# Two attention layers on eight cores: five additions into x go from VectorE to ScalarE and GpSimd

## The chip, the cores and the metric

The kernel runs on the 8 cores of one Trainium2 chip. Every core takes one image of the batch and does all of the work for it; the cores exchange nothing. The metric is device time in microseconds (us) of the slowest core, one launch.

## What is computed

x has 8 images of 512 channels by 32x32 = 1024 pixels, fp32. Two layers follow each other; layer 0 begins with a group norm (32 groups), layer 1 has none. Cut to what matters, for one image:

```python
def layer(x, w_qkv, w_proj, ...):           # x: 512 channels, 1024 pixels
    xn = group_norm(x) if first else x
    q, k, v = split(w_qkv @ xn + b_qkv)     # 8 heads of 64 channels
    for each head h:
        s = (q[h] * scale).T @ k[h]         # 1024 x 1024 scores
        a[h] = softmax(s) @ v[h]
    out = w_proj @ concat(a) + b_proj + x   # layer 0: times 2 ** -0.5
```

## The kernel before

**Tiling.** x stands in SBUF as `acc` (128 partitions, 4 channel blocks, 1024 pixels) and the projection's results are added into it in place. The 8 heads are 4 pairs p = 0..3. A layer has 32 steps (`STEPS`); step s handles pair s // 8 and 128 query pixels, and makes two units, 2s and 2s+1, one for each head: a tile of 128 x 1024 scores.

**The path of a unit.** TensorE writes the scores to one of three two-bank PSUM slots (`scores`, L343; it waits until the exponentials have freed the slot, L339). VectorE takes the row maxima (`maxima`, L575). ScalarE takes the exponentials and row sums (`exps`, L453). VectorE inverts the sums (`inverse`, L580), GpSimd scales the rows (`scale_probs`, L772), VectorE transposes 32x32 blocks (`turn`, L591). Four units make a quarter of a pair; the SP queue then moves its blocks into place with 16 DMAs (`shuffle`, L264), once the buffer `pt` is free (`pt_used`, counted up by ScalarE's `keep_o`, L477). The last quarter of a layer is turned by TensorE instead (`turn_unit`, L359) and copied out half by ScalarE and half by VectorE (`keep_turned`, L486 and L612).

**Attention output and projection.** For every quarter TensorE multiplies by v (`attend`, L374, key `("pv", p, quarter)`). ScalarE takes the result out (`keep_o`, L478 and L479), GpSimd makes the rest of its split (`rest_o`, L788), and TensorE then projects it in two parts (`project_out`, L389, key `("proj", p, quarter, part)`). Each part is a 128 x 512 tile in one of two PSUM banks, `ps_small`, which the groups take in turn; a group starts when the one before in its bank has been taken out (`small_free`). VectorE takes every projection part out and adds it into `acc` in one instruction (`add_projection`, L601).

**The order of the work** is written out by hand. TensorE runs the scores of step s+1, then the items of step s; the other engines take the items of step s-1 in step s, which they call `before`. Late in a layer the items are these: step 26 has proj(2,1,1); step 27 has proj(2,2,0) and pv(2,3); step 28 has proj(2,2,1); step 29 has proj(2,3,0) and pv(3,0); step 30 has proj(2,3,1); step 31 has none. Within a step VectorE does maxima(2s), inverse(2s-1), turn(2s-2), the projection part, maxima(2s+1), inverse(2s), turn(2s-1). ScalarE does exps(2s), one input, exps(2s+1), then `keep_o`. GpSimd does scale(2s), scale(2s+1), then `rest_o`, then the rest of a weight tile (`rest_w`, L782).

**The layer's end.** After step 31, in this order: pv(3,1), turn 60, proj(3,0,0), turn 61, proj(3,0,1), turn 62, turn 63, proj(3,1,0), proj(3,1,1) (`END_A`); pv(3,3), pv(3,2) (`END_B`); the last four projection parts (`END_C`). pv(3,3) uses the PSUM bank of proj(3,1,0). Transposes reuse the score slots: turn 63 waits until both halves of turn 60 are copied out (L356).

Of the kernel before, what the change touches and what calls it, by code (L numbers as in the profile page):

```python
# [33 lines left out]
def schedule(layer):  # L34
# [14 lines left out]
    for p in range(PAIRS):  # L49
        for quarter in range(4):  # L50
# [17 lines left out]

WEIGHTS = [("k", 1, 0), ("q", 1, 1), ("v", 2, 3), ("v", 3, 4), ("o", 0, 5), ("k", 2, 6), ("q", 2, 8), ("o", 1, 11),
           ("k", 3, 13), ("o", 2, 18), ("q", 3, 19), ("v", 4, 20), ("v", 5, 21), ("k", 4, 24), ("q", 4, 25), ("o", 3, 27)]  # L70


def group_banks():
# [11 lines left out]
def build(nc, x, w, b, gn, pb, y):  # L85
# [9 lines left out]
    with ExitStack() as ctx:  # L95
# [3 lines left out]
        def sem(name):  # L99
            return ctx.enter_context(nc.semaphore(name))  # L100
# [46 lines left out]
        turned_out = [sem(f"turned_out_{name}") for name in ("act", "dve")]  # L147
        small_free = [sem(f"small_free{i}") for i in range(2)]
        to_act = sem("to_act")
        to_dve = sem("to_dve")  # L150
        o_out = sem("o_out")
        o_split = sem("o_split")
# [81 lines left out]
        def turned_place(u, half):  # L234

            b, h = u // 2 % 2, u % 2
            return pt[u // 4 % 2][:, :, 4 * half:4 * half + 4, h, b * QUAD:(b + 1) * QUAD].rearrange("p a c i -> p c a i")

        def quarter_cols(quarter):

# [36 lines left out]
        def _(pe):  # L277
# [100 lines left out]
            def project_out(layer, key):  # L378

                _, p, quarter, part = key  # L380
                if quarter == 0 and part == 0:

                    pe.wait_ge(w_ready["o"], 1).then_inc(w_ready["o"], -1)
                if part == 0:
                    pe.wait_ge(o_split, 1).then_inc(o_split, -1)
                out = start_small(layer, key)
                for i in range(2):
                    for n, (wl, o) in enumerate(((HI, o_hi), (HI, o_lo), (LO, o_hi))):
                        last = nc.tensor.matmul(out[:, i * 256:(i + 1) * 256], wo[p % 2][:, wl, 2 * part + i, :], o[:, quarter % 2, :], start=n == 0, stop=n == 2)  # L389
                last.then_inc(to_dve, 1)  # L390

            def group_mean(key):

# [43 lines left out]
        def _(act):  # L437
# [18 lines left out]
            def keep_qk(layer, key):  # L456

                kind, pair, half = key
                n = bank[layer, key]
                act.wait_ge(to_act, 1).then_inc(to_act, -1)  # L460
                nc.scalar.activation((qs if kind == "q" else ks)[:, pair % 2, halves[half]], ps_m[n][:], ACT.Identity, bias=bias_at(layer, pair, "qk".index(kind)),
                                     scale=SCALE if kind == "q" else 1.0).then_inc(small_free[n], 1)

# [8 lines left out]
            def keep_o(layer, key):  # L472
# [7 lines left out]
                act.sem_inc(small_free[n], 1)  # L480
                act.sem_inc(o_out, 1)

            def keep_turned(layer, u):

                act.wait_ge(to_act, 1).then_inc(to_act, -1)
                nc.scalar.activation(turned_place(u, 0), turned_from(layer, u, 0), ACT.Copy).then_inc(turned_out[0], 1)  # L486

            def take(layer, key):
                if key[0] in "qk":
                    keep_qk(layer, key)  # L490
                elif key[0] == "v":
                    keep_v(layer, key)
                elif key[0] == "pv":
                    keep_o(layer, key)
                elif key[0] == "turn":
                    keep_turned(layer, key[1])

            def finish(layer, pixels, c):

# [33 lines left out]
            for layer in range(LAYERS):  # L533
                before = BETWEEN
                for step in range(STEPS):
                    inputs = [key for key in before if key[0] in "qkv"]
                    exps(layer, 2 * step)
                    for key in inputs[:1]:
                        take(layer, key)
                    exps(layer, 2 * step + 1)  # L540
                    for key in inputs[1:] + [key for key in before if key[0] == "pv"]:
                        take(layer, key)
                    for n, kind, pair, at in passes(layer):
                        if at + 1 == step:
                            next_stage(n)
                    for n, kind, pair, at in passes(layer):
                        if at == step:

                            act.wait_ge(stage_ready[n % 2], 16).then_inc(stage_ready[n % 2], -16)
                            round_w(kind, pair, stage[n % 2][:], w_hi)  # L550
                    before = steps[layer][step]
                for key in before + END_A:
                    take(layer, key)
                for c in range(KC):
                    finish(layer, halves[0], c)
                for key in END_B:
                    take(layer, key)
                for pixels in (halves[1:] if layer + 1 < LAYERS else OUTPUT[1:]):
                    for c in range(KC):
                        finish(layer, pixels, c)  # L560
                if layer + 1 < LAYERS:
                    for key in (FIRST_K, FIRST_Q, SECOND_K):
                        take(layer + 1, key)

        @block.vector
        def _(dve):
# [159 lines left out]
            for layer in range(LAYERS):  # L726
                before = []
                for step in range(STEPS):
                    projections = [key for key in before if key[0] == "proj"]
                    behind_q = bool(projections) and before[0][0] == "q"  # L730
                    maxima(layer, 2 * step)
                    if step:
                        inverse(layer, 2 * step - 1)
                        turn(layer, 2 * step - 2)
                    if not behind_q:
                        for key in projections:
                            add_projection(layer, key)
                    maxima(layer, 2 * step + 1)
                    inverse(layer, 2 * step)
                    if behind_q:  # L740
                        for key in projections:
                            add_projection(layer, key)
                    if step:
                        turn(layer, 2 * step - 1)
                    before = steps[layer][step]
                inverse(layer, 2 * STEPS - 1)
                for key in before + END_A:
                    take(layer, key)
                if layer + 1 < LAYERS:
                    for c in range(KC):  # L750
                        split_hi(0, c)
                    for c in range(KC // 2, KC):
                        rest_x(layer + 1, 0, c, acc)
                for key in END_C:
                    take(layer, key)
                if layer + 1 < LAYERS:
                    for c in range(KC):
                        split_hi(1, c)
                    for c in range(KC // 2, KC):
                        rest_x(layer + 1, 1, c, acc)  # L760

        @block.gpsimd
        def _(pool):
# [21 lines left out]
            def rest_o(quarter):  # L785

                pool.wait_ge(o_out, 1).then_inc(o_out, -1)  # L787
                nc.gpsimd.tensor_tensor(o_lo[:, quarter % 2, :], o_sum[:, quarter % 2, :], o_hi[:, quarter % 2, :].bitcast(F32), ALU.subtract).then_inc(o_split, 1)  # L788

            def inverse_root():  # L790

                pool.wait_ge(var_ready, 1).then_inc(var_ready, -1)
                nc.gpsimd.tensor_tensor(rstd[:], rstd[:], power[:], ALU.pow).then_inc(rstd_ready, 1)
# [15 lines left out]
            for layer in range(LAYERS):  # L809
                before = []  # L810
                for step in range(STEPS):
                    scale_probs(layer, 2 * step)
                    scale_probs(layer, 2 * step + 1)
                    for key in before:
                        if key[0] == "pv":
                            rest_o(key[2])
                    for n, kind, pair, at in passes(layer):
                        if at == step:
                            rest_w(kind, pair, stage[n % 2][:])
                            pool.sem_inc(stage_used[n % 2], 1)  # L820
                    before = steps[layer][step]
                for key in before + END_A:
                    if key[0] == "pv":
                        rest_o(key[2])
                if layer + 1 < LAYERS:
                    for c in range(KC // 2):
                        rest_x(layer + 1, 0, c, acc)
                for key in END_B:
                    rest_o(key[2])
                if layer + 1 < LAYERS:  # L830
                    for c in range(KC // 2):
                        rest_x(layer + 1, 1, c, acc)
# [38 lines left out]
```

## Time and profile before

| | |
|---|---|
| median of 3 runs | 487.72 us (486.93 to 488.29) |
| the profiled execution, its own time | 487.11 us |
| its span on the slowest core (core 3) | 485.4 us |
| spans of the eight cores | 481.9 to 485.4 us |
| busy on core 3: TensorE, VectorE, ScalarE, GpSimd | 92%, 76%, 52%, 44% of the span |

A span runs from a core's first to its last instruction; the time of the execution has 1.7 us more around it. Busy shares are means over the whole span, so they say little of a single stage. All rows shown further down are of core 3 where they don't name another.

### The profile page before, as it was taken

The numbers are of one execution on the slowest core, as the hardware profiler recorded it, in microseconds if no ns is written. First come the engines' busy times: TensorE is split into PE (matmuls) and PEld (weight loads), VectorE is DVE, ScalarE is ACT, GpSimd is POOL, SyncE is SP. The second block draws the span as 40 slices with busy tenths as digits, with TensorE's granted clock in tenths as the row PEclk, the third lists the DMA queues.
The fourth block names the chain that finished last, engine by engine and source line by source line (L and its number), as shares of the span: only waits on it lengthen the run. The fifth ranks groups of instructions, "written<-read, shape, count | busy, mean of one in ns | idle before, by whom it ended". The sixth has DMA issues, their size and how long they took to land. (4 is left out here: it accounts for less than half of the span.)

```text
span 485.4 us, 8499 instructions; the slowest of 8 cores (481.9 to 485.4 us)
## 1 busy us (share of the span) xinstructions
PE 447.1 (92%) x2756; PEld 293.7 (61%) x2756; DVE 368.1 (76%) x502; ACT 252.6 (52%) x437; POOL 214.2 (44%) x205
## 2 busy tenths in 40 slices
PE   0389999999999999988999999999999999988995
PEld 0267767665666656544876776765566665644584
DVE  3555776888888868888765577688888886889842
ACT  1536565555646545554543556555564654555554
POOL 1033455545544644654332345554553453346511
PEclk9999999999999999988999999999999999999999
DMA  7400576997878888878700057789788775777863
GB/s 196 108 1 1 145 184 171 207 207 171 204 182 185 177 190 191 203 184 195 163 2 2 18 143 193 176 189 212 185 200 185 174 194 129 168 182 182 190 161 123
DMA packets 32171, 76.08 MB, mean 157 GB/s; under 512 B 10112, under 2 KB 11136, under 8 KB 32128
## 3 DMA queue, kind: packets, MB, share of 16 engines
q1 hardware_dynamic: 26784, 68.71, 59.5%
q10 hardware_dynamic: 5344, 6.84, 6.7%
q8 instruction: 22, 0.36, 0.3%
q14 instruction: 21, 0.17, 0.1%
HBM read 10.51 MB, written 2.10 MB: 26 GB/s over the span
## 5 line engine op out<-in xcount | busy, mean ns | idle before, releaser
L772 POOL TENSOR_SCALAR probs<-probs,row_inv 128x1024 f32<-128x1024 f32 x120 | 134.8, 1123 | 202.2 <-POOLq L771 101.2
L575 DVE TENSOR_REDUCE neg_max<-ps_scores 128x1 f32<-128x1024 f32 x128 | 154.9, 1212 | 78.5 <-DVEq L574 78.0
L453 ACT ACTIVATE probs<-ps_scores,neg_max 128x1024 f32<-128x1024 f32 x120 | 134.3, 1119 | 135.0 <-ACTq L449 134.1
L591 DVE STREAM_TRANSPOSE probs_blocks<-probs 128x1024 f32<-128x1024 f32 x120 | 146.9, 1224 | 0.0
L343 PE MATMUL ps_scores<-k_heads,q_heads 64*128 64x512 f32 x512 | 129.9, 626 | 10.0 <-ACT probs L453 7.4
L374 PE MATMUL ps_small<-probs_t,v_pixels 128*64 128x256 f32 x1024 | 117.1, 382 | 1.8 <-issue 1.0
L374 PEld LDWEIGHTS ps_small<-probs_t,v_pixels 128*64 128x64 f32 x1024 | 73.1, 137 | 36.4 <-issue 2.3
L343 PEld LDWEIGHTS ps_scores<-k_heads,q_heads 64*128 64x128 f32 x512 | 44.7, 188 | 60.3 <-issue 44.4
L389 PEld LDWEIGHTS ps_small<-o_hi,w_o 128*128 128x128 f32 x256 | 44.1, 190 | 36.3 <-issue 36.0
L389 PE MATMUL ps_small<-o_hi,w_o 128*128 128x256 f32 x256 | 61.4, 304 | 1.1 <-PEq L283 1.1
L311 PE MATMUL ps_small<-xs,w_k 128*128 128x512 f32 x192 | 49.5, 409 | 4.3 <-DVE xs L675 3.5
L601 DVE TENSOR_TENSOR acc<-ps_small,acc 128x512 f32<-128x512 f32 x64 | 42.6, 666 | 13.2 <-DVEq L599 12.7
L325 PEld LDWEIGHTS ps_small<-w_v,xs 128*128 128x128 f32 x384 | 47.0, 191 | 6.2 <-issue 6.1
L325 PE MATMUL ps_small<-w_v,xs 128*128 128x256 f32 x384 | 49.0, 285 | 0.0
L311 PE MATMUL ps_small<-xs,w_q 128*128 128x512 f32 x192 | 47.5, 396 | 0.0
L311 PEld LDWEIGHTS ps_small<-xs,w_k 128*128 128x128 f32 x192 | 36.6, 196 | 15.6 <-issue 4.8
L311 PEld LDWEIGHTS ps_small<-xs,w_q 128*128 128x128 f32 x192 | 35.2, 188 | 14.6 <-issue 7.6
L389 PE MATMUL ps_small<-o_lo,w_o 128*128 128x256 f32 x128 | 36.3, 284 | 0.0
L788 POOL TENSOR_TENSOR o_lo<-o_sum,o_hi 128x256 fp32r<-128x256 f32 x32 | 23.6, 739 | 16.5 <-POOLq L787 16.5
L389 PEld LDWEIGHTS ps_small<-o_lo,w_o 128*128 128x128 f32 x128 | 24.5, 191 | 0.2
L453 ACT ACTIVATION_READ_ACCUMULATOR probs<-ps_scores,neg_max 128x1 f32 x120 | 23.1, 193 | 0.0
L478 ACT ACTIVATE o_hi<-ps_small,bias 128x256 fp32r<-128x256 f32 x32 | 15.0, 468 | 12.1 <-ACTq L476 12.1
(63 smaller groups left out, 229.6 us busy)
## 6 DMA issues: line engine op xcount, KB each, us to landing
probs_t<-probs_blocks SPq DMA_DIRECT2D x480, 128.0 KB, 2.7
w_stage<-w ACTq DMA_DIRECT2D x26, 256.0 KB, 4.4
acc<-x SPq DMA_DIRECT2D x8, 256.0 KB, 5.7
probs_t<-w SPq DMA_DIRECT2D x4, 256.0 KB, 10.1
y<-acc SPq DMA_DIRECT2D x4, 256.0 KB, 2.6
y<-acc SPq DMA_DIRECT2D x8, 128.0 KB, 2.0
w_stage<-w SPq DMA_DIRECT2D x2, 256.0 KB, 10.2
gnw<-gn ACTq DMA_DIRECT2D x1, 2.0 KB, 7.2
```

The lines of the kernel that those rows point to most:

```text
L311: last = nc.tensor.matmul(out[:], wt[kind][:, wl, k, :], xs[:, xl, k, halves[half]], start=n == 0, stop=n == len(terms) - 1)
L325: last = nc.tensor.matmul(out[:, i * 256:(i + 1) * 256], xs[:, xl, k, pixels], wv[:, wl, k, :], start=m == 0, stop=m == len(terms) - 1)
L343: last = nc.tensor.matmul(ps_s[(first + h) % SLOTS][:, halves[half]], qs[rows, p % 2, qb * P:(qb + 1) * P], ks[rows, p % 2, halves[half]], ...
L374: last = nc.tensor.matmul(out[h * D:(h + 1) * D, 0:256], vst[:, p, c, h * D:(h + 1) * D], pt[quarter % 2][:, :, c, h, :].rearrange("p a (b ...
L389: last = nc.tensor.matmul(out[:, i * 256:(i + 1) * 256], wo[p % 2][:, wl, 2 * part + i, :], o[:, quarter % 2, :], start=n == 0, stop=n == 2)
L453: nc.scalar.activation(probs_of(layer, u), ps_s[n % SLOTS][:], ACT.Exp, bias=neg_max[:, u % 2:u % 2 + 1], accum_out=row_sum[:, u % 2:u % 2 ...
L478: nc.scalar.activation(o_hi[:, quarter % 2, :], ps_m[n][:, 0:256], ACT.Identity, bias=bias_at(layer, p, 2))
L575: nc.vector.tensor_reduce(neg_max[:, u % 2:u % 2 + 1], ps_s[(2 * layer * STEPS + u) % SLOTS][:], AX_X, ALU.max, negate=True).then_inc(max_ ...
L591: done = nc.vector.transpose(blocks[g % 3][:, :, :, u % 2, u // 2 % 2, :].rearrange("p t c i -> p c t i"), probs_of(layer, u).rearrange("p ...
L601: add = nc.vector.tensor_tensor(at, ps_m[n][:].rearrange("p (c q) -> p c q", c=2), at, ALU.add)
L772: nc.gpsimd.tensor_scalar(probs_of(layer, u), probs_of(layer, u), row_inv[:, u % 8:u % 8 + 1], 1.0, ALU.mult, ALU.mult).then_inc(probs_rea ...
L788: nc.gpsimd.tensor_tensor(o_lo[:, quarter % 2, :], o_sum[:, quarter % 2, :], o_hi[:, quarter % 2, :].bitcast(F32), ALU.subtract).then_inc( ...
```

## The change

Five projection parts of each layer, those of `BY_POOL`, no longer go through VectorE. ScalarE copies such a part out of PSUM into a place in SBUF (`keep_part`), waits until that copy is complete, and frees the bank. GpSimd adds it into `acc` (`add_part`). The places are the two halves of `qs[:, 0]`, the q tile of the pairs 0 and 2, which the scores of pair 3 don't read; the third and later parts wait until the addition two before is done. The first q of the next layer waits for all additions, and so does VectorE before `END_A`, since it goes on adding into `acc` there. ScalarE takes a part between the two exponentials of its step; GpSimd adds it behind both scalings, and where the same step has a `rest_o`, ahead of it.

```diff
+BY_POOL = [("proj", 2, 1, 1), ("proj", 2, 2, 0), ("proj", 2, 2, 1), ("proj", 2, 3, 0), ("proj", 2, 3, 1)]
...
+        def part_place(n):
+            return qs[:, 0, halves[n % 2]]
...
-                last.then_inc(to_dve, 1)
+                last.then_inc(to_act if key in BY_POOL else to_dve, 1)
...
                 act.wait_ge(to_act, 1).then_inc(to_act, -1)
+                if key == FIRST_Q and layer > 0:
+                    act.wait_ge(part_added, len(BY_POOL) * layer)
...
+            def keep_part(layer, key):
+                n = BY_POOL.index(key)
+                act.wait_ge(to_act, 1).then_inc(to_act, -1)
+                if n > 1:
+                    act.wait_ge(part_added, len(BY_POOL) * layer + n - 1)
+                nc.scalar.activation(part_place(n), ps_m[bank[layer, key]][:], ACT.Copy).then_inc(part_out, 1)
+                act.wait_ge(part_out, len(BY_POOL) * layer + n + 1)
+                act.sem_inc(small_free[bank[layer, key]], 1)
...
-                    inputs = [key for key in before if key[0] in "qkv"]
+                    inputs = [key for key in before if key[0] in "qkv" or key in BY_POOL]
...
-                    projections = [key for key in before if key[0] == "proj"]
+                    projections = [key for key in before if key[0] == "proj" and key not in BY_POOL]
...
                 inverse(layer, 2 * STEPS - 1)
+                dve.wait_ge(part_added, len(BY_POOL) * (layer + 1))
                 for key in before + END_A:
                     take(layer, key)
...
+            def add_part(layer, key):
+                _, p, quarter, part = key
+                n = BY_POOL.index(key)
+                pool.wait_ge(part_out, len(BY_POOL) * layer + n + 1)
+                at = acc[:, 2 * part:2 * part + 2, quarter_cols(quarter)]
+                nc.gpsimd.tensor_tensor(at, part_place(n).rearrange("p (c q) -> p c q", c=2), at, ALU.add).then_inc(part_added, 1)
...
                         if key[0] == "pv":
                             rest_o(key[2])
+                        elif key in BY_POOL:
+                            add_part(layer, key)
```

## Rows read from the trace of the kernel before

**Rows 1.** The page: busy time, share of the span and instructions of each engine.
```profile
PE 447.1 (92%) x2756; PEld 293.7 (61%) x2756; DVE 368.1 (76%) x502; ACT 252.6 (52%) x437; POOL 214.2 (44%) x205
```

**Rows 2.** Timeline, layer 1, steps 27 to 30: start, us, engine, line, [idle before].
```profile
437.07 1.99 PE L343 MATMUL ps_scores<-k_heads,q_heads 64*128 64x512 f32 x8 [1.84 <-ACT probs L453]
...
439.90 3.67 PE L374 MATMUL ps_small<-probs_t,v_pixels 128*64 128x256 f32 x32
...
441.05 1.12 ACT L453 ACTIVATE probs<-ps_scores,neg_max 128x1024 f32<-128x1024 f32 x1 [0.59 <-ACTq L449]
...
443.50 1.99 PE L343 MATMUL ps_scores<-k_heads,q_heads 64*128 64x512 f32 x8
...
445.63 1.22 DVE L575 TENSOR_REDUCE neg_max<-ps_scores 128x1 f32<-128x1024 f32 x1 [0.58 <-DVEq L574]
...
448.24 1.99 PE L343 MATMUL ps_scores<-k_heads,q_heads 64*128 64x512 f32 x8 [1.85 <-ACT probs L453]
```

**Rows 3.** Groups by line and form: xcount | busy us, mean ns | idle before.
```profile
L601 DVE TENSOR_TENSOR acc<-ps_small,acc 128x512 f32<-128x512 f32 x64 | 42.6, 666 | 13.2 <-DVEq L599 12.7
...
L469 ACT ACTIVATE v_pixels<-ps_small 128x512 f32<-128x512 f32 x16 | 9.6, 598 | 13.0 <-ACTq L468 13.0
...
L782 POOL TENSOR_TENSOR w_o<-w_stage,w_o 128x512 fp32r<-128x512 f32 x8 | 10.2, 1272 | 0.0
...
L777 POOL TENSOR_TENSOR xs<-acc,xs 128x512 fp32r<-128x512 f32 x4 | 5.9, 1490 | 10.7 <-DVE xs L681 10.7
```

**Rows 4.** Timeline, layer 1: what leads to pv(3,1), SP's DMA issues included.
```profile
443.83 1.22 DVE L591 STREAM_TRANSPOSE probs_blocks<-probs 128x1024 f32<-128x1024 f32 x1
443.96 1.11 ACT L453 ACTIVATE probs<-ps_scores,neg_max 128x1024 f32<-128x1024 f32 x1 [1.71 <-ACTq L449]
...
445.07 0.47 ACT L478 ACTIVATE o_hi<-ps_small,bias 128x256 fp32r<-128x256 f32 x1
...
445.14 4.85 SPq L264 DMA_DIRECT2D probs_t<-probs_blocks  x8
...
458.51 3.67 PE L374 MATMUL ps_small<-probs_t,v_pixels 128*64 128x256 f32 x32 [0.95 <-issue]
```

**Rows 5.** Timeline, layer 1, step 29: the split of pv(2,3) and its projection.
```profile
448.21 0.72 POOL L788 TENSOR_TENSOR o_lo<-o_sum,o_hi 128x256 fp32r<-128x256 f32 x1
...
450.16 0.39 PE L389 MATMUL ps_small<-o_hi,w_o 128*128 128x256 f32 x1
```

**Rows 6.** Timeline, layer 0, step 31: TensorE's scores, then GpSimd's queue.
```profile
228.41 1.99 PE L343 MATMUL ps_scores<-k_heads,q_heads 64*128 64x512 f32 x8
...
232.04 1.12 POOL L772 TENSOR_SCALAR probs_blocks<-probs_blocks,row_inv 128x1024 f32<-128x1024 f32 x1 [2.96 <-POOLq L787]
...
233.13 0.72 POOL L788 TENSOR_TENSOR o_lo<-o_sum,o_hi 128x256 fp32r<-128x256 f32 x1
...
233.84 1.12 POOL L772 TENSOR_SCALAR probs_blocks<-probs_blocks,row_inv 128x1024 f32<-128x1024 f32 x1
...
235.28 1.12 POOL L772 TENSOR_SCALAR probs_blocks<-probs_blocks,row_inv 128x1024 f32<-128x1024 f32 x1 [0.33 <-POOLq L771]
```

**Rows 7.** Timeline, layer 0, END_A: VectorE's first copy, its additions, TensorE's pv(3,3).
```profile
236.09 0.69 DVE L612 COPY probs_t<-ps_scores 128x512 f32<-128x512 f32 x1 [1.00 <-DVEq L611]
...
236.81 0.69 DVE L601 TENSOR_TENSOR acc<-ps_small,acc 128x512 f32<-128x512 f32 x1
...
240.86 0.69 DVE L601 TENSOR_TENSOR acc<-ps_small,acc 128x512 f32<-128x512 f32 x1
...
241.84 7.13 PE L374 MATMUL ps_small<-probs_t,v_pixels 128*64 128x256 f32 x64 [0.42 <-PEq L283]
```

**Rows 8.** Timeline, layer 1: pv(3,3) on core 3.
```profile
469.11 7.13 PE L374 MATMUL ps_small<-probs_t,v_pixels 128*64 128x256 f32 x64 [0.42 <-PEq L283]
```

**Rows 9.** Timeline, layer 0, scores behind an idle stretch, and a stretch's busy times and clock.
```profile
207.55 3.66 PE L343 MATMUL ps_scores<-k_heads,q_heads 64*128 64x512 f32 x8 [1.84 <-ACT probs L453]
...
207.50:211.20 3.70, 3.65 (x9) 1.25 (x9) 2.80 (x4) 1.73 (x3) 1.87 (x3) 0.54 1.01 252
```

More of the change, by code:

```diff
@@ L149, in build @@
         to_act = sem("to_act")
+        part_out = sem("part_out")
+        part_added = sem("part_added")
         to_dve = sem("to_dve")
@@ L496, in take @@
                     keep_turned(layer, key[1])
+                elif key in BY_POOL:
+                    keep_part(layer, key)
             def finish(layer, pixels, c):
@@ L816, in _ @@
                             rest_o(key[2])
+                        elif key in BY_POOL:
+                            add_part(layer, key)
                     for n, kind, pair, at in passes(layer):
```

## The prediction

> **What bounds the kernel now.** I read the page first. TensorE is busy for 92% of the span and VectorE for 76% [rows 1], so taking work from VectorE pays only where TensorE waits for VectorE. The shares can't say where that is; the timeline of the steps that the change touches can. It gives a cycle of two steps. In the odd step 29 of layer 1 the scores start at 443.50 with no idle time before them, straight behind pv(2,3), which took 3.67 us from 439.90: TensorE alone sets that point. They end at 445.49. VectorE had been idle for 0.58 us and starts maxima(58) at 445.63, and TensorE, idle for 1.85 us, starts the next scores at 448.24, one maximum (1.2 us) and one exponential (1.1 us) later [rows 2]. No projection part lies on this chain: VectorE's additions stand between maxima(2s) and maxima(2s+1), and the scores of the next step wait only for unit 2s. In the even step 28 the exponential that TensorE needs starts at 441.05 and is over at 442.17, 1.3 us before the scores at 443.50, which wait behind pv anyway. An earlier maximum of an even step is spare time. The 1.84 us of idle before 437.07 are of the same kind [rows 2]. So I look for what else hangs on the five parts: the start of a DMA burst, GpSimd's queue, and VectorE's new wait.
>
> **What is removed.** Five additions of 0.67 us a layer [rows 3], 3.3 us of VectorE, 6.7 us in both layers. By the above the steps get no shorter. One thing does come earlier. In layer 1 TensorE waits 0.95 us for the blocks of pv(3,1), at 458.51. The SP queue began to move them at 445.14, right behind turn(55), which began at 443.83, and `keep_o` of pv(2,3), which began at 445.07 behind the exponential of unit 57 at 443.96 [rows 4]. Without the additions of steps 27 and 28 VectorE is 0.57 us earlier at maxima(56) at most, limited to 0.54 by the scores, and then another 0.57 at maxima(57): 1.1 us. ScalarE's queue then decides: pv(2,3) ends at 439.90 + 3.67 = 443.57 and the exponential of unit 57 at about 443.97, its sum 0.1 later, so `keep_o` starts near 444.15, 0.92 us earlier. The burst and its landing come 0.9 us earlier, and of the 0.95 almost nothing is left. In layer 0 this core had no such wait: from the scores at 228.41 [rows 6] to pv(3,3) at 241.84 [rows 7] it took 13.43 us, in layer 1 about one more (below). Gain: 0.9 us.
>
> **What ScalarE gets.** Five copies of 128x512 out of PSUM, 0.60 us each by the copies of v [rows 3]; with the wait for its own completion I take 0.8. In step 28 they fit into the gap of 1.71 us before the exponential of unit 57 [rows 4], and the same gap is there in the others. Bounds: nothing, and 0.3 us in step 31, where the exponential of unit 63 may move from S+5.3 to S+5.5 (S is defined below). GpSimd reaches that unit later still, so I take nothing. PSUM banks come free at about the same time as before.
>
> **What GpSimd gets.** Five additions with both inputs in SBUF. The trace has none with these names; nearest is the rest of a weight tile, same shape, two SBUF inputs: 1.27 us. The rest of xs, same shape again, takes 1.49 us beside VectorE's casts [rows 3]. I take 1.27, since VectorE works out of PSUM or transposes beside these additions, and keep 1.49 for the upper end. In a queue an instruction starts 0.03 us before the last has ended by the rows (a scaling of 1.12 every 1.09), so an addition moves what is behind it by 1.24. The Trainium skill ("SBUF — State Buffer", the section on the two separate sides) says that VectorE and GpSimd share a port pair as an exclusive lock, taken by a VectorE instruction in a two-port mode or with two SBUF inputs. By that rule the additions stay at 1.27 here, as VectorE runs nothing of that kind in steps 27 to 31, and the longer 1.49 beside casts agrees with it.
>
> First place: step 28's list puts add_part(2,2,0) ahead of `rest_o` of pv(2,3). In layer 1 `rest_o` ran from 448.21 to 448.93 and TensorE wanted its result at 450.16 [rows 5]. It now ends at 448.21 + 1.24 + 0.72 = 450.17, so TensorE is some 0.15 us late. In layer 0 core 3 ran part of these steps at the lower clock [rows 9], so TensorE asks later and I take nothing. At 1.49 it is 0.4.
>
> Second place, the layer's end. Let S be the start of the scores of step 31, 228.41 in layer 0. GpSimd's scaling of unit 61 starts at 232.04 = S+3.63, tied to maxima(62) and so to TensorE. Behind it now follow `rest_o` of pv(3,0) at 233.13, unit 62 at 233.84 and unit 63 at 235.28, nearly back to back (0.33 idle) [rows 6]. With the change the queue is: scaling 61 (1.09), add(2,3,0) (1.24), `rest_o` (0.71), scaling 62 (1.09), scaling 63 (1.09), add(2,3,1) (1.27). It ends at S+3.63+6.49 = S+10.12.
>
> **The added wait.** VectorE may not start `END_A` before that. With 0.1 for the signal it starts its first copy at S+10.2. Before, it was at 236.09 = S+7.68 [rows 7]: 2.5 us late. Queued behind it are the copy of turn 60, add(3,0,0), the copy of 61, add(3,0,1), the copies of 62 and 63, and add(3,1,0), six pitches of 0.72 (236.09 to 236.81). Before they had gaps, 4.77 us in all (236.09 to 240.86); now they run without one, 4.32, and 0.45 us are won back. add(3,1,0) starts at S+14.5 and pv(3,3), which needs its bank, 0.98 later as before (240.86 to 241.84) [rows 7]: S+15.5, where it was S+13.43. Layer 0 loses 2.07 us. TensorE's own work between is no limit: turn 63 needs the copy of turn 60, at S+11.0, and proj(3,1,1) needs the bank of add(3,0,1), at S+13.1. What follows pv(3,3), up to the first scores of layer 1, goes in order behind it and moves as one.
>
> In layer 1 pv(3,1) started at 458.51 [rows 4] and pv(3,3) at 469.11 [rows 8], 10.60 later. Without the 0.95 of wait the one would have been at 457.56 and the other at 468.16, the same point as S+13.43 of layer 0, for which S is 454.7. Now it is S+15.5 again. So the same 2.07 is paid and the 0.9 is given back.
>
> **The sum** on the profiled execution: layer 0 +2.07; layer 1 +2.07 - 0.9 + 0.15 = +1.3; together +3.4. Its own time of 487.11 (span 485.4, 1.7 around it) becomes 490.5. The median of the runs stood 0.6 higher, 487.72, and becomes 491.1, slower by 0.7%. The other cores pay about the same, so the slowest stays so.
>
> **The rivals.**
> A. TensorE falls to its half clock in the new gaps of `END_A`. Behind 1.84 us of idle, scores took 3.66 us instead of 1.99, at a granted clock of 0.54 over that stretch, near 1.2 instead of 2.4 GHz: 1.7 us [rows 9]. The new gaps are about 0.5, 0.4 and 1.5 us. For it: they come close together. Against: in layer 1 the same 1.84 us ahead of 437.07 cost nothing, the scores behind it took 1.99 [rows 2]. Once on the slowest core it gives 492.8. The Trainium skill ("TensorE: Matmul & The Clock Gate", Part 1) says that the clock has two states and falls after idleness; by that rule the new gaps count against the change, and the rows that fell after 1.84 us agree with it. GpSimd's additions at 1.49 would add 0.22 for each of the two on the end's chain, and 0.25 in step 29: under 1.4 in both layers, 492.5 at most. I put both together.
> B. The other side: VectorE bounds the steps after all. Then 5 x 0.57 us a layer come back, 5.7, and against the 4.1 of both ends the kernel is faster by 1.6, 486.1. For it: VectorE is 76% busy [rows 1], and its idle time before maxima(58) is only 0.58. Against: behind each even step's exponential 1.3 us are spare before TensorE is done [rows 2]. It decides only if the scores of step 29 or 31 start earlier than behind pv.
> C. VectorE's late start is hidden, because copies of turned units aren't what pv(3,3) waits for. Then only the 0.9 is left: 486.8, no difference that can be told. Against: the bank of pv(3,3) is freed by VectorE in order, and its 0.42 us of idle before pv(3,3) show that it waits already [rows 7].
>
> **Chances and range.** The forecast 0.66, A 0.17, B 0.07, C 0.05, the rest 0.05. Up to 0.3% (1.5 us) a measurement here can't be told from no change. Slower by more than that: forecast, A and some of the rest, 0.87. Same: C and a part of the forecast's lower tail, 0.07. Faster: B, 0.06. The lower end takes a wait of 0.9 given back in both layers and 0.4 of spread: 491.1 - 0.9 - 0.4 = 489.8, and some room for a shorter queue, 489.3. The upper end takes A once with a core that had no wait to give back: 493.5.
>
> **What would show it.** VectorE's first L612 of each layer starts about 10.2 us after the scores of step 31 and is released by GpSimd; it was 7.7. pv(3,3) starts 15.5 after them, it was 13.4 and 14.4. The wait of 0.95 before pv(3,1) in layer 1 is gone and `keep_o` of pv(2,3) is 0.9 us earlier. The additions on GpSimd take 1.27 us. The two-step cycle of TensorE in steps 27 to 31 keeps its length. I am wrong if that cycle gets shorter, or if pv(3,3) doesn't move with VectorE's first copy.

## The result and the profile after

| | before | changed |
|---|---|---|
| median of 6 runs | 487.96 us (486.93 to 488.33) | 490.01 us (489.46 to 490.93) |
| ratio, 95% interval | | 1.0046 (1.0023 to 1.0068) |
| spans of the eight cores, profiled execution | 481.9 to 485.4 us | 483.2 to 487.9 us |

The kernel became slower, by 2.05 us; the interval allows 1.1 to 3.3 us. The forecast was slower by 3.4, just outside that interval. In some runs below, of the kernel before too, the cores of one die or of both had a much lower granted clock and took up to 562 us; the ratios and mean spans leave these runs out.

Shares say as little as before. The page of the changed kernel (core 6, its slowest), its line of busy time, answers to [rows 1]: VectorE 6.7 us less, ScalarE 5.1 and GpSimd 12.3 us more.
```profile
PE 448.7 (92%) x2756; PEld 293.7 (60%) x2756; DVE 361.4 (74%) x492; ACT 257.7 (53%) x447; POOL 226.5 (46%) x215
```

All timelines of the changed kernel below are of core 3, on which the clock did not drop in the steps shown. Its groups by line and form answer to [rows 3] (columns: count | busy us, mean ns | idle before):
```profile
L821 POOL TENSOR_TENSOR acc<-q_heads,acc 128x512 f32<-128x512 f32 x10 | 12.8, 1277 | 0.0
L807 POOL TENSOR_TENSOR w_o<-w_stage,w_o 128x512 fp32r<-128x512 f32 x8 | 10.2, 1281 | 0.0
...
L501 ACT ACTIVATE q_heads<-ps_small 128x512 f32<-128x512 f32 x10 | 5.9, 590 | 0.0
```
The addition takes 1.28 us and the copy 0.59, like the nearest rows of before.

**Steps 28 and 29, layer 1** (timeline: start, us, engine, line, [idle before]). They answer to [rows 2, 4, 5]. L353 are the scores, L384 pv, L463 the exponentials, L501 the new copy, L490 `keep_o`, L821 the new addition, L813 `rest_o`, L399 the projection.
```profile
436.96 3.67 PE L384 MATMUL ps_small<-probs_t,v_pixels 128*64 128x256 f32 x32
...
438.63 1.19 DVE L599 TENSOR_REDUCE neg_max<-ps_scores 128x1 f32<-128x1024 f32 x1
...
438.72 0.59 ACT L501 ACTIVATE q_heads<-ps_small 128x512 f32<-128x512 f32 x1
...
439.94 1.11 ACT L463 ACTIVATE probs<-ps_scores,neg_max 128x1024 f32<-128x1024 f32 x1 [0.63 <-ACTq L459]
...
440.57 1.99 PE L353 MATMUL ps_scores<-k_heads,q_heads 64*128 64x512 f32 x8
...
441.04 0.47 ACT L490 ACTIVATE o_hi<-ps_small,bias 128x256 fp32r<-128x256 f32 x1
...
445.28 1.27 POOL L821 TENSOR_TENSOR acc<-q_heads,acc 128x512 f32<-128x512 f32 x1
445.31 1.99 PE L353 MATMUL ps_scores<-k_heads,q_heads 64*128 64x512 f32 x8 [1.84 <-ACT probs L463]
...
446.50 0.74 POOL L813 TENSOR_TENSOR o_lo<-o_sum,o_hi 128x256 fp32r<-128x256 f32 x1
...
447.54 0.35 PE L399 MATMUL ps_small<-o_hi,w_o 128*128 128x256 f32 x1 [0.25 <-PEq L293]
```
Three readings. TensorE's idle time of 1.84 us before the scores of step 30 is what it was: the relief of VectorE shortens no step. `keep_o` starts 4.08 us behind pv(2,3) (436.96 to 441.04), before 5.17 (439.90 to 445.07), so it is 1.09 us earlier. And the projection of step 29 now waits for `rest_o`: it starts 2.23 us behind the scores (445.31 to 447.54), before 1.92 (448.24 to 450.16), 0.3 us late.

**Step 31 and END_A, layer 1**, answering to [rows 6, 7, 8]; L636 is VectorE's copy, L625 its addition, L797 the scaling.
```profile
452.02 1.99 PE L353 MATMUL ps_scores<-k_heads,q_heads 64*128 64x512 f32 x8
...
454.84 3.67 PE L384 MATMUL ps_small<-probs_t,v_pixels 128*64 128x256 f32 x32
...
455.64 1.12 POOL L797 TENSOR_SCALAR probs_blocks<-probs_blocks,row_inv 128x1024 f32<-128x1024 f32 x1 [3.25 <-POOLq L796]
...
456.73 1.28 POOL L821 TENSOR_TENSOR acc<-q_heads,acc 128x512 f32<-128x512 f32 x1
...
457.96 0.73 POOL L813 TENSOR_TENSOR o_lo<-o_sum,o_hi 128x256 fp32r<-128x256 f32 x1
...
458.67 2.22 POOL L797 TENSOR_SCALAR probs_blocks<-probs_blocks,row_inv 128x1024 f32<-128x1024 f32 x2
...
460.84 1.29 POOL L821 TENSOR_TENSOR acc<-q_heads,acc 128x512 f32<-128x512 f32 x1
...
462.27 0.69 DVE L636 COPY probs_t<-ps_scores 128x512 f32<-128x512 f32 x1 [3.48 <-DVEq L635]
...
462.87 0.68 DVE L625 TENSOR_TENSOR acc<-ps_small,acc 128x512 f32<-128x512 f32 x1
463.47 0.68 DVE L636 COPY probs_t<-ps_scores 128x512 f32<-128x512 f32 x1
464.07 0.68 DVE L625 TENSOR_TENSOR acc<-ps_small,acc 128x512 f32<-128x512 f32 x1
...
465.86 0.68 DVE L625 TENSOR_TENSOR acc<-ps_small,acc 128x512 f32<-128x512 f32 x1
...
466.84 7.13 PE L384 MATMUL ps_small<-probs_t,v_pixels 128*64 128x256 f32 x64 [1.00 <-PEq L293]
```
GpSimd's six instructions follow each other without a gap, the last ends at 462.13, and VectorE, idle for 3.48 us, starts its first copy 0.14 later. pv(3,1) starts without a wait. pv(3,3) waits 1.00 us for its bank, before 0.42.

The same points read off the timelines of all eight cores, with S as the start of the scores of step 31 (before from the trace of before). They are used for every experiment:

| kernel | pv(3,1) - S, mean of layers 0, 1 | first copy - S | pv(3,3) - pv(3,1), layers 0, 1 | steps 29 to 31, no clock drop | drops |
|---|---|---|---|---|---|
| before | 3.05, 3.34 | 7.7 to 8.7 | 10.61, 10.61 | 11.16 | 11 |
| changed | 2.84, 2.82 | 10.25 | 11.98, 12.00 | 11.45 | 13 |
| four parts | 3.02, 2.82 | 7.7 (once 9.3) | 10.61, 10.61 | 11.45 | 12 |
| fifth part only | 3.23, 2.91 | 9.47 | 10.97, 11.14 | 11.16 | 12 |
| wait moved | 2.83, 2.82 | 7.7 to 7.8 | 10.61, 10.61 | 11.45 | 10 |
| rest first | 3.08, 2.82 | 10.25 | 11.74, 12.01 | 11.16 | 19 |
| both | 2.88, 2.82 | 7.7 to 8.0 | 10.61, 10.61 | 11.16 | 7 |
| first two, rest first | 2.92, 2.82 | 7.7 to 8.5 | 10.61, 10.61 | 11.16 | 9 |
| third and fourth | 3.24, 3.09 | 7.7 to 8.9 | 10.61, 10.61 | 11.16 | 11 |

"Drops" counts, over eight cores and two layers of one execution, the stretches in steps 27 to 31 at a granted clock of 0.5. All of them fall on the scores of steps 28 and 30, each behind 1.84 us of idle. From pv(3,1) to the end of pv(3,3) in layer 0, and to the last matmul in layer 1, the granted clock was 1.00 on every core, in all nine executions. A drop lengthens two steps from 11.16 by 1.5 to 1.7 us. 2.82 is pv(3,1) without a wait.

### The profile page after: what moved, and what is told of

It reads as the page before. It is cut to its first block and busy times, and to the rows that moved or that the text cites. A ratio compares the mean times of both kernels' runs of the same rounds, so it can differ in the third digit from the quotient of the medians.

```text
span 487.9 us, 8519 instructions; the slowest of 8 cores (483.2 to 487.9 us)
## 1 busy us (share of the span) xinstructions
PE 448.7 (92%) x2756; PEld 293.7 (60%) x2756; DVE 361.4 (74%) x492; ACT 257.7 (53%) x447; POOL 226.5 (46%) x215
## 5 line engine op out<-in xcount | busy, mean ns | idle before, releaser
L797 POOL TENSOR_SCALAR probs<-probs,row_inv 128x1024 f32<-128x1024 f32 x120 | 134.7, 1123 | 197.7 <-POOLq L796 104.3
L463 ACT ACTIVATE probs<-ps_scores,neg_max 128x1024 f32<-128x1024 f32 x120 | 134.2, 1118 | 131.5 <-ACTq L459 130.6
L353 PE MATMUL ps_scores<-k_heads,q_heads 64*128 64x512 f32 x512 | 130.4, 629 | 10.0 <-ACT probs L463 7.4
L384 PE MATMUL ps_small<-probs_t,v_pixels 128*64 128x256 f32 x1024 | 117.2, 382 | 2.0 <-PEq L293 2.0
L384 PEld LDWEIGHTS ps_small<-probs_t,v_pixels 128*64 128x64 f32 x1024 | 73.1, 137 | 36.8 <-issue 2.8
L353 PEld LDWEIGHTS ps_scores<-k_heads,q_heads 64*128 64x128 f32 x512 | 44.5, 187 | 60.2 <-issue 43.5
L399 PEld LDWEIGHTS ps_small<-o_hi,w_o 128*128 128x128 f32 x256 | 44.7, 193 | 37.8 <-issue 37.5
L399 PE MATMUL ps_small<-o_hi,w_o 128*128 128x256 f32 x256 | 62.6, 308 | 1.4 <-PEq L293 1.4
L625 DVE TENSOR_TENSOR acc<-ps_small,acc 128x512 f32<-128x512 f32 x54 | 36.1, 668 | 13.0 <-DVEq L623 12.7
L399 PE MATMUL ps_small<-o_lo,w_o 128*128 128x256 f32 x128 | 36.5, 286 | 0.0
L813 POOL TENSOR_TENSOR o_lo<-o_sum,o_hi 128x256 fp32r<-128x256 f32 x32 | 23.9, 748 | 14.5 <-POOLq L812 14.5
L399 PEld LDWEIGHTS ps_small<-o_lo,w_o 128*128 128x128 f32 x128 | 24.8, 193 | 0.2
L463 ACT ACTIVATION_READ_ACCUMULATOR probs<-ps_scores,neg_max 128x1 f32 x120 | 23.0, 192 | 0.0
L604 DVE RECIPROCAL row_inv<-row_sum 128x1 f32<-128x1 f32 x128 | 19.1, 149 | 4.3 <-ACT probs_blocks L463 3.8
```

The source lines that it names most:

```text
L353: last = nc.tensor.matmul(ps_s[(first + h) % SLOTS][:, halves[half]], qs[rows, p % 2, qb * P:(qb + 1) * P], ks[rows, p % 2, halves[half]], ...
L384: last = nc.tensor.matmul(out[h * D:(h + 1) * D, 0:256], vst[:, p, c, h * D:(h + 1) * D], pt[quarter % 2][:, :, c, h, :].rearrange("p a (b ...
L463: nc.scalar.activation(probs_of(layer, u), ps_s[n % SLOTS][:], ACT.Exp, bias=neg_max[:, u % 2:u % 2 + 1], accum_out=row_sum[:, u % 2:u % 2 ...
L604: nc.vector.reciprocal(row_inv[:, u % 8:u % 8 + 1], row_sum[:, u % 2:u % 2 + 1]).then_inc(inv_ready, 1)
L625: add = nc.vector.tensor_tensor(at, ps_m[n][:].rearrange("p (c q) -> p c q", c=2), at, ALU.add)
L797: nc.gpsimd.tensor_scalar(probs_of(layer, u), probs_of(layer, u), row_inv[:, u % 8:u % 8 + 1], 1.0, ALU.mult, ALU.mult).then_inc(probs_rea ...
```

## The experiments

Each kernel was timed in 5 rounds against the kernel before on the same chip. Each edit is a diff to the changed kernel. Besides the time, which is that of the slowest core, I give the span averaged over the eight cores and over the runs, because a drop on one core moves the slowest core by 1.6 us; its standard error is 0.1 to 0.15 us. It was 484.0 for the kernel before beside the first four experiments, 483.6 beside the other three, and 486.4 for the changed kernel in its own six runs, which were made at another time, so small differences to it say little. S stays the start of the scores of step 31.

### Four parts: is the fifth the loss?

```diff
-BY_POOL = [("proj", 2, 1, 1), ("proj", 2, 2, 0), ("proj", 2, 2, 1), ("proj", 2, 3, 0), ("proj", 2, 3, 1)]
+BY_POOL = [("proj", 2, 1, 1), ("proj", 2, 2, 0), ("proj", 2, 2, 1), ("proj", 2, 3, 0)]
```

> Only the first four parts of each layer go by ScalarE and GpSimd; the fifth, proj(2,3,1), stays with VectorE. S is the start of the scores of step 31. Theory 1 (VectorE's wait for the fifth addition at the end of GpSimd's queue is the loss): VectorE's first copy of END_A goes back from S+10.25 to S+7.7 and pv(3,3) from S+14.8 to S+13.4; the wait before pv(3,1) stays gone (pv(3,1) at S+2.8) and steps 29 to 31 stay 0.29 us longer (11.45), since add_part(2,2,0) is still ahead of rest_o. Against the kernel before that is -0.85 + 0.29 in a layer without a clock drop and 0 to +0.29 in one with a drop, so the time is 0 to 1.1 us below before. Theory 2 (every moved part costs alike, through ScalarE's copies and GpSimd's slower additions): four fifths of the loss of 2.05 us stay, about +1.6 us over before. Theory 3 (TensorE's lower clock in the gaps of END_A): pv(3,3) as in theory 1, but the granted clock near the layer's end rises against the changed kernel.

Measured: ratio 0.9994 (0.9968 to 1.0020), mean span 484.0, the same as before. The first copy is back at S+7.7, pv(3,3) 10.61 behind pv(3,1), and steps 29 to 31 stay at 11.45. In one of the 16 layers pv(3,1) came 1.6 us late; the other 15 had no wait. Taking away one part of five took away the whole loss that can be told, so theory 2 falls. Theory 3 has little left: the changed kernel shows no drop in `END_A`, and pv(3,3) alone comes 1.2 and 1.4 us earlier in the two layers (from S+14.82 to S+13.63 and S+13.43), which is all of the 2.4 us of mean span. The gain over the kernel before that I had thought possible, up to 1.1 us, did not show.

### The fifth part only

```diff
-BY_POOL = [("proj", 2, 1, 1), ("proj", 2, 2, 0), ("proj", 2, 2, 1), ("proj", 2, 3, 0), ("proj", 2, 3, 1)]
+BY_POOL = [("proj", 2, 3, 1)]
```

> Only the fifth part of each layer, proj(2,3,1), goes by ScalarE and GpSimd. Theory 1: GpSimd's queue is one addition shorter than in the changed kernel, its last addition starts near S+8.0 instead of S+8.8, VectorE's first copy near S+9.45 and pv(3,3) near S+14.0. But keep_o of pv(2,3) isn't earlier, so the wait of 0.6 to 1.0 us before pv(3,1) is back wherever the clock didn't drop, and there the kernel before had pv(3,3) at S+14.0 to S+14.5 as well: the new wait is hidden behind it. Time: 0 to +0.6 us a layer over before, 0.0 to 0.2% slower. Theory 2: one fifth of the loss, +0.4 us, but with VectorE's first copy where it was in the kernel before (S+7.7 to S+8.7).

Measured: ratio 1.0042 (1.0021 to 1.0063), mean span 485.4, 1.35 us over before. The timeline of core 4, layer 1 (scores of step 31, pv(3,1), last addition, first copy, pv(3,3)):
```profile
453.80 1.99 PE L353 MATMUL ps_scores<-k_heads,q_heads 64*128 64x512 f32 x8
...
457.34 3.67 PE L384 MATMUL ps_small<-probs_t,v_pixels 128*64 128x256 f32 x32 [0.64 <-issue]
...
461.85 1.29 POOL L821 TENSOR_TENSOR acc<-q_heads,acc 128x512 f32<-128x512 f32 x1
...
463.27 0.69 DVE L636 COPY probs_t<-ps_scores 128x512 f32<-128x512 f32 x1 [2.70 <-DVEq L635]
...
467.94 7.13 PE L384 MATMUL ps_small<-probs_t,v_pixels 128*64 128x256 f32 x64 [0.42 <-PEq L293]
```
The points are those expected: first copy at S+9.47, pv(3,3) at S+14.04, and the wait before pv(3,1) is back. Here the two waits overlap and pv(3,3) comes at S+14.14, no later than in the kernel before. The time was above what I expected: in 12 of the 16 layers pv(3,1) had a wait of 0.2 us or less to hide behind, in 11 of them with a drop, and up to 0.6 us were paid there. That makes 0.4 and 0.5 us in the mean (10.97 and 11.14 against 10.61), 0.9 of the 1.35. Counted from S, with pv(3,1) where it was in either execution, it is only 0.5 and 0.1, so the rest of the 1.35 stays open. Against the changed kernel the first copy moved from S+10.25 to S+9.47 and pv(3,3) from S+14.82 to S+14.04: one for one.

### The wait moved, nothing else

```diff
-                dve.wait_ge(part_added, len(BY_POOL) * (layer + 1))
+                dve.wait_ge(part_added, len(BY_POOL) * layer + 1)
                 for key in before + END_A:
                     take(layer, key)
...
+                dve.wait_ge(part_added, len(BY_POOL) * (layer + 1))
                 for key in END_C:
                     take(layer, key)
```
`END_A` adds into the columns of quarters 0 and 1; of the five only proj(2,1,1) writes there. The wait for all five is needed only ahead of `END_C`.

> The changed kernel with all five parts, but VectorE waits before END_A only for the first addition of the layer (the one whose columns it adds to there) and for all five before END_C. Every instruction and every engine's order are unchanged. Theory 1: VectorE's first copy at S+7.7 to S+7.9, pv(3,3) at S+13.4, steps 29 to 31 still 11.45; time 0 to 1.1 us below before, 2 to 3 us below the changed kernel. Theory 2: the loss stays, since all moved work is still there: about +2 us over before. Theory 3: as theory 1 in the marks, with a higher granted clock.

Measured: ratio 0.9986 (0.9961 to 1.0012), mean span 483.8, 2.6 us below the changed kernel's. Core 4, layer 1 (scores of step 31, pv(3,1), first copy, pv(3,3)):
```profile
453.53 1.99 PE L353 MATMUL ps_scores<-k_heads,q_heads 64*128 64x512 f32 x8
...
456.36 3.67 PE L384 MATMUL ps_small<-probs_t,v_pixels 128*64 128x256 f32 x32
...
461.23 0.69 DVE L636 COPY probs_t<-ps_scores 128x512 f32<-128x512 f32 x1 [0.93 <-DVEq L635]
...
466.96 7.13 PE L384 MATMUL ps_small<-probs_t,v_pixels 128*64 128x256 f32 x64 [0.42 <-PEq L293]
```
All moved work is still there and the loss is gone. This is the cleanest of the runs: the place of one wait is the cost of the change. The mean granted clock was also higher than in the changed kernel, 0.994 against 0.992, as theory 3 would have it; but pv(3,3) comes 1.39 us earlier in each layer (S+13.43 against S+14.82), 2.8 us in both, and that alone is all of the 2.6.

### rest_o ahead of the addition

```diff
                     for key in before:
                         if key[0] == "pv":
                             rest_o(key[2])
-                        elif key in BY_POOL:
+                    for key in before:
+                        if key in BY_POOL:
                             add_part(layer, key)
```

> The changed kernel with one order changed: GpSimd does a step's rest_o ahead of its addition. Theory 1: TensorE no longer waits for the split of pv(2,3), so steps 29 to 31 go from 11.45 back to 11.16 us in layers without a clock drop; the queue at the layer's end is as long as before, so VectorE's first copy stays at S+10.25 and pv(3,3) at S+14.8. Time: 0.3 to 0.6 us below the changed kernel, still about 1.5 us over the kernel before. Theory 2: no difference to the changed kernel.

Measured: ratio 1.0068 (1.0044 to 1.0093), mean span 487.0. The points came as expected (11.16 again, first copy at S+10.25; on three cores a wait of 0.1 to 1.2 us before pv(3,1) is back in layer 0), the time did not: 490.71, where 0.3 to 0.6 us below the changed kernel's 490.01 were expected. The two intervals overlap, so the time can't tell these two kernels apart. What went the other way is the clock. This execution has 19 drops against 13, and over the runs the mean granted clock was 0.991 against 0.992. In layer 1 all eight cores fell; on core 7 the scores of step 28 took 3.50 us instead of 1.99. The timeline's row, and that core's stretch beside it (TensorE busy, granted clock, DMA share, GB/s):
```profile
436.19 3.50 PE L353 MATMUL ps_scores<-k_heads,q_heads 64*128 64x512 f32 x8 [1.84 <-ACT probs L463]
```
```profile
436.50:439.90 3.40, 3.40 (x9) 0.50 0.93 215
```
Every drop stands behind the same 1.84 us of idle that other cores and executions pass at full clock. Why this kernel had more of them was not settled, nor why some wait before pv(3,1) came back.

### Both edits

The two diffs above together:

```diff
-                dve.wait_ge(part_added, len(BY_POOL) * (layer + 1))
+                dve.wait_ge(part_added, len(BY_POOL) * layer + 1)
...
+                dve.wait_ge(part_added, len(BY_POOL) * (layer + 1))
                 for key in END_C:
...
-                        elif key in BY_POOL:
+                    for key in before:
+                        if key in BY_POOL:
```

> All five parts moved, VectorE's wait moved as in the run with the moved wait, and GpSimd does rest_o ahead of its addition. Theory 1 (the loss is the wait, the gain is the earlier DMA burst): steps 29 to 31 11.16 us without a clock drop, pv(3,1) at S+2.8 with now and then some tenths of wait, VectorE's first copy at S+7.7, pv(3,3) at S+13.4. Mean over the eight cores 0.3 to 0.7 us below the kernel before, the time 0 to 1 us below. Theory 2 (the moved work itself costs): above the kernel before. Theory 3 (clock): the marks as in theory 1 but a mean granted clock below that of the kernel before, which eats the gain.

Measured: ratio 0.9975 (0.9955 to 0.9995), 486.04 us, mean span 482.8, 0.8 us below before. Faster than both kernels. Core 3, layer 1 (scores of steps 29, 30, 31, pv(3,1), first copy, pv(3,3)):
```profile
440.02 1.99 PE L353 MATMUL ps_scores<-k_heads,q_heads 64*128 64x512 f32 x8
444.76 1.99 PE L353 MATMUL ps_scores<-k_heads,q_heads 64*128 64x512 f32 x8 [1.84 <-ACT probs L463]
...
451.19 1.99 PE L353 MATMUL ps_scores<-k_heads,q_heads 64*128 64x512 f32 x8
454.00 3.67 PE L384 MATMUL ps_small<-probs_t,v_pixels 128*64 128x256 f32 x32
458.88 0.69 DVE L636 COPY probs_t<-ps_scores 128x512 f32<-128x512 f32 x1 [0.92 <-DVEq L635]
...
464.61 7.13 PE L384 MATMUL ps_small<-probs_t,v_pixels 128*64 128x256 f32 x64 [0.42 <-PEq L293]
```
On this core there is no wait before pv(3,1), none for the split and none of the added kind at the end; elsewhere pv(3,1) waits at most 0.3 us. The mean granted clock, 0.9939, was not below that of the kernel before (0.9934), so theory 3's loss is not there. The difference, 0.0005 of 484 us, is some 0.2 us by my estimate and may be the clock's part in the 0.8.

### The first two parts only, and the third and fourth only

```diff
-BY_POOL = [("proj", 2, 1, 1), ("proj", 2, 2, 0), ("proj", 2, 2, 1), ("proj", 2, 3, 0), ("proj", 2, 3, 1)]
+BY_POOL = [("proj", 2, 1, 1), ("proj", 2, 2, 0)]
```
```diff
-BY_POOL = [("proj", 2, 1, 1), ("proj", 2, 2, 0), ("proj", 2, 2, 1), ("proj", 2, 3, 0), ("proj", 2, 3, 1)]
+BY_POOL = [("proj", 2, 2, 1), ("proj", 2, 3, 0)]
```
The first of the two kernels also has `rest_o` ahead of the addition, by the diff shown above.

> Only the first two parts, proj(2,1,1) and proj(2,2,0), are moved, with rest_o ahead of the addition on GpSimd. They are the two whose additions stood ahead of turn(55) and keep_o of pv(2,3). Theory 1: the whole gain of the change is here: turn(55) and keep_o of pv(2,3) come 0.9 us earlier, the wait before pv(3,1) goes (S+2.8 to S+3.0 in both layers), VectorE's first copy at S+7.7, pv(3,3) at S+13.4. Mean over the cores 0.3 to 0.7 us below the kernel before. Rival: the wait before pv(3,1) went because of all five, as TensorE or the SP queue was relieved in steps 29 to 31; then 0.2 to 0.6 of it stays.

Measured: ratio 0.9980 (0.9960 to 1.0001), 486.08 us, mean span 482.7, 0.9 us below before. pv(3,1) at S+2.92 and S+2.82. The interval of the time just reaches no change; the mean span and the points are those of the kernel with both edits. As far as these runs can tell, the whole gain is in these two parts.

> Only the third and fourth parts, proj(2,2,1) and proj(2,3,0), are moved. Theory 1: nothing is gained, since VectorE's earlier maxima of steps 29 and 30 hold up nobody: pv(3,1) waits as in the kernel before (S+3.4 to S+3.9 where the clock didn't drop), steps 29 to 31 at 11.16, VectorE's first copy as before, pv(3,3) 10.6 us behind pv(3,1). Mean over the cores within 0.2 us of the kernel before. Rival (VectorE bounds the steps): steps 29 to 31 below 11.16 us.

Measured: ratio 1.0006 (0.9985 to 1.0027), mean span 483.8 against 483.6. Core 3, layer 1 (scores of steps 29 and 31, pv(3,1)):
```profile
441.40 1.99 PE L353 MATMUL ps_scores<-k_heads,q_heads 64*128 64x512 f32 x8
...
452.56 1.99 PE L353 MATMUL ps_scores<-k_heads,q_heads 64*128 64x512 f32 x8
...
455.76 3.67 PE L384 MATMUL ps_small<-probs_t,v_pixels 128*64 128x256 f32 x32 [0.31 <-issue]
```
11.16 us for two steps although VectorE has two additions less there, and a wait before pv(3,1): up to 1.2 us on the cores without a drop. VectorE's relief in steps 29 and 30 is worth nothing that can be told.

## Why the prediction was right, and where it was off

The direction and the cause were right, the size was too large: 3.4 us forecast, 2.05 measured. Of the three marks that decide, VectorE's first copy and the wait before pv(3,1) were met; pv(3,3) was not. Point by point:

- **TensorE sets the steps.** Right. Steps 29 to 31 never went below 11.16 us, with any number of parts moved. The rival that VectorE bounds them is refuted by the run with the third and fourth part.
- **ScalarE's copies, priced at nothing.** Right: 0.59 us each. With all five copies and the wait moved the kernel is not measurably slower than before.
- **`keep_o` of pv(2,3) 0.9 us earlier, the wait before pv(3,1) gone.** Right: 1.09 earlier, and 2.82 after S in nearly every layer. The run with the first two parts shows that it is they that do it. Over all cores the gain is small, 0.2 and 0.5 us in the mean of a layer (3.05 and 3.34 to 2.8), as a clock drop in the steps before hides the wait; the forecast had priced core 3 alone, 0 and 0.9.
- **GpSimd's additions.** 1.28 us for the forecast 1.27. They run beside VectorE's reductions and transposes at the lower of my two bounds, and the last one of a layer, during which VectorE stands idle, takes the same (1.29 at 460.84). The Trainium skill ("SBUF — State Buffer", the section on the two separate sides) says that a VectorE instruction in a two-port mode or with two SBUF inputs can block GpSimd. The trace agrees: VectorE's reductions and additions there read PSUM, its transposes have one input, and nothing slowed the additions.
- **The split of pv(2,3) late by 0.15 in layer 1.** The mechanism is right, the size was 0.29: from the end of `rest_o` (447.24) to TensorE's start (447.54) 0.3 us pass, and I had counted about 0.1. In the run with `rest_o` first it is gone. In layer 0 it is paid as well, unless the clock has dropped.
- **VectorE's first copy at S+10.2.** Measured S+10.25. The queue of six instructions was added up rightly.
- **pv(3,3) at S+15.5.** This is the term that was mis-sized: it came at S+14.82, so a layer lost 1.39 us and not 2.07. The step that failed is "six pitches of 0.72". I took the pitch from 236.09 to 236.81 [rows 7], but there VectorE was running into TensorE's results: the part that it added at 236.81 was finished only 0.16 us before, at 236.65.
```profile
236.37 0.28 PE L389 MATMUL ps_small<-o_hi,w_o 128*128 128x256 f32 x1
```
  Behind a late start all results are ready, and it starts a copy or an addition every 0.60 us (462.27, 462.87, 463.47, 464.07; 465.86 is 3.59 after 462.27, six times 0.60). The layer's end had 1.18 us of slack (4.77 less 3.59) and not 0.45. Twice 0.68 us is about the 1.35 by which the forecast was too large.
- **Rival A, the clock in the gaps of END_A.** Not seen: in the profiled executions of the changed kernel, of the fifth part only and of the one with `rest_o` first, all with VectorE's late start, no drop lies there. All are in steps 27 to 31. The Trainium skill ("TensorE: Matmul & The Clock Gate", Part 1) says that the clock falls after idleness. The drops agree with it in so far as each stands behind a gap of 1.84 us, though of all 288 such gaps in the nine executions only 104 brought a drop; the new gaps, the longest 1.00 us, didn't bring one on.
- **Rival C, a late start that is hidden.** In part true, by the 1.18 us of slack, which is why the fifth part alone costs 0.6 and behind the fourth 1.39.

With the measured terms core 3 of the profiled execution before would have lost 1.39 + 1.39 + 0.29 - 1.0 = 2.1 us. That this is the measured 2.05 is in part luck, as it is one core of one execution, with a drop in layer 0 that hid the wait there. Over all cores pv(3,3) moved from S+13.66 and S+13.95 to S+14.82, 1.2 and 0.9 us, and steps 29 to 31 cost 0.3 more in the layers without a drop; the mean span rose by 2.4 us against that beside the first four experiments.

What stays open is the clock. By my estimate mean granted clocks of 0.991 to 0.994 are worth over 1 us (0.003 of 484 us is 1.4), and no run shows what set them. The changed kernel's 0.992 against 0.993 for the kernel before may hold some tenths of its loss.

## What to carry to other kernels

Work given to an idle engine is paid where somebody must wait for that engine to finish: look for the last moved piece, what stands ahead of it in its queue, and put the wait at the first instruction that touches the same data. Here a wait for one addition instead of five, and one order turned round, made a gain of about 1 us out of a loss of 2. Take the pitch of a queue that starts late from stretches where it ran without waiting, since a pitch out of a stretch that kept step with another engine is that engine's.

## What was not expected of the hardware

TensorE's granted clock falls or holds behind one and the same idle gap. In the executions profiled, the scores behind 1.84 us of idle took 1.99 us on some cores and 2.4 to 3.7 on others, and the number of drops went from 7 to 19 for the 32 such gaps in steps 27 to 31 of two layers on eight cores. One core's drop, 1.6 us, is as large as the effects sought, so the mean over the cores and the distances between fixed points tell more than the slowest core's time.
